# Cross-attention with stationary values on column tiles, separate denominators and full-width reciprocals

## What was changed

The values become the stationary operand: 32 columns (two heads) for each of the four pair chunks, each writing its own 32 partitions of the output, then 128 columns for the chunk of last keys; 256 tokens of `expT` stream. The denominators are sums of the same kind, with stationary ones (`O1`, `O2`) that give each head's denominator on 16 partitions, in a bank of their own and ahead of the sums. VectorE takes the reciprocal of all 512 columns of that bank where it took 32 columns, and multiplies. The result already has channels on partitions, so the four transposes of the quotient go; ScalarE and VectorE split it from SBUF. In the beginning the mask load is one run of bytes per partition where it had one piece per batch and partition, the feed-forward weights are loaded later on another queue, and some preparations move behind the first steps or into the first bodies.

```diff
-            sp.wait_ge(v_0, 1)
-            sp.dma_start(msk8[:, :, 0:J], bass.AP(tensor=mask.tensor, offset=mask.offset, ap=[[0, J], [J, NB], [1, J]])).then_inc(ld_m8, 16)
+            sp.dma_start(msk8[:].rearrange("p b k -> p (b k)"), bass.AP(tensor=mask.tensor, offset=mask.offset, ap=[[0, J], [1, NB * J]])).then_inc(ld_m8, 16)
...
+            def reciprocals(b):
+
+                dve.wait_ge(p_den, b + 1)
+                ge(dve, v_o2, b)
+                vec.reciprocal(rden[:], ps[:, 5, :]).then_inc(v_rd, 1)
+
             def cross_attention(b):
                 dve.wait_ge(p_av, b + 1)
-                av = ps[:, 4:6, 0:2 * NG].rearrange("p t (h i) -> p t h i", i=HD + 1)
-                ge(dve, v_o2, b)
-                vec.reciprocal(rden[:], av[:, :, :, HD]).then_inc(v_rd, 1)
                 dve.wait_ge(v_rd, b + 1)
-                ge(dve, p_o2T, b)
-                vec.tensor_tensor(o2[:].rearrange("p t (h i) -> p t h i", h=H), av[:, :, :, 0:HD],
-                                  rden[:, :, :, None].broadcast_to([P, NT, H, HD]), ALU.mult).then_inc(v_o2, 1)
+                ge(dve, a_o2T, b)
+                vec.tensor_tensor(o2[:], ps[:, 4, :], rden[:], ALU.mult).then_inc(v_o2, 1)
+
+            def low_quotient(b):
+                dve.wait_ge(a_o2T, b + 1)
+                vec.scalar_tensor_tensor(out=o2T[1][:].rearrange("p k n -> p (k n)"), in0=o2[:], scalar=VUP,
+                                         in1=o2T[0][:].rearrange("p k n -> p (k n)"), op0=ALU.mult, op1=ALU.subtract).then_inc(v_o2Tl, 1)
 
...
                 if t_:
+                    reciprocals(b)
                     cross_attention(b)
...
                 if t_:
-                    dve.wait_ge(a_o2T, b + 1)
-                    low(7, o2T, VUP, v_o2Tl)
+                    low_quotient(b)
                 if there(b + 3):
                     aggregate(0, b + 3)
-                if only(b, -2):
+                if only(b, -1):
                     block_scales(0)
+                if only(b, 0):
                     block_scales(1)
...
+            def high_quotient(b):
+
+                act.wait_ge(v_o2, b + 1)
+                ge(act, p_out, b)
+                sc.activation(o2T[0][:].rearrange("p k n -> p (k n)"), o2[:], ACT.Copy, scale=VUP).then_inc(a_o2T, 1)
...
+            def denominators(b, par):
+
+                pe.wait_ge(g_one, b + 1)
+                for g in range(2):
+                    o = slice(g * N, (g + 1) * N)
+                    for j in range(NPAIR):
+                        if g == 0:
+                            pe.wait_ge(a_e, exps_until(b, max(2, 1 + j)))
+                        te.matmul(ps[32 * j:32 * j + 32, 5, o], O1[par][:].rearrange("p a i -> p (a i)"), expT[:, 1 + j, g, :],
+                                  start=True, stop=False)
+                    last = te.matmul(ps[:, 5, o], O2[par][:], expT[:, 0, g, :], start=False, stop=True)
+                last.then_inc(p_den, 1)
+
             def weighted_values(b, par):
 
-                pe.wait_ge(a_e, exps_until(b, 0))
-                for t in range(NT):
-                    for g in range(2):
-                        te.matmul(ps[:, 4 + t, g * NG:(g + 1) * NG], expT[:, 0, g, t * P:(t + 1) * P],
-                                  V2[par][:, g * HG:(g + 1) * HG].rearrange("p h i -> p (h i)"), start=True, stop=False)
-                        for j in range(NPAIR):
-                            if t == 0 and g == 0 and j > 1:
-                                pe.wait_ge(a_e, exps_until(b, 1 + j))
-                            c0 = g * NG + j * 2 * (HD + 1)
-                            last = te.matmul(ps[:, 4 + t, c0:c0 + 2 * (HD + 1)], expT[:, 1 + j, g, t * P:(t + 1) * P],
-                                             V1[par][:, g * NPAIR + j].rearrange("p a i -> p (a i)"), start=False, stop=(j == NPAIR - 1))
+                pe.wait_ge(a_v1, b + 1)
+                pe.wait_ge(v_v2, b + 1)
+                for g in range(2):
+                    o = slice(g * N, (g + 1) * N)
+                    for j in range(NPAIR):
+                        te.matmul(ps[32 * j:32 * j + 32, 4, o], V1[par][:, g * NPAIR + j].rearrange("p a i -> p (a i)"),
+                                  expT[:, 1 + j, g, :], start=True, stop=False)
+                    last = te.matmul(ps[:, 4, o], V2[par][:, g * HG:(g + 1) * HG].rearrange("p h i -> p (h i)"), expT[:, 0, g, :],
+                                     start=False, stop=True)
                 last.then_inc(p_av, 1)
 
...
                 if t_:
-                    pe.wait_ge(a_v1, b + 1)
-                    pe.wait_ge(v_v2, b + 1)
-                    pe.wait_ge(g_one, b + 1)
+                    denominators(b, par)
                     weighted_values(b, par)
...
-                if t_:
-                    pe.wait_ge(v_o2, b + 1)
-                    transpose_tiles(7, o2, p_o2T)
...
                 if s:
                     pe.wait_ge(a_xn[1], b + 2)
+                    ge(pe, v_o2, b + 1)
                     queries(4, 4, xn2T, v_xl[1], b + 2, p_q2)
```

More of the change, by code:

```diff
@@ L112, in attention_phase @@
         A2 = sb("A2", [P, 2], F32)
-        AV1 = sb("AV1", [P, H], F32)
+        AM = sb("AM", [P, 2, HD], F32)
         AUG1 = sb("AUG1", [P, 2, P], BF16)
@@ L122, in attention_phase @@
         bias = sb("bias", [P, D], F32)
-        msk8 = sb("msk8", [J, NB, JP], U8)
+        msk8 = sb("msk8", [J, NB, J], U8)
         hidden = sb("hidden", [J, NB, JP], BF16)
@@ L178, in attention_phase @@
         K2 = [[sb(f"K2{i}_{part}", [P, 2, HG, JB], F16) for part in range(2)] for i in range(2)]
-        V1 = [sb(f"V1{i}", [P, H // 2, 2, HD + 1], F32) for i in range(2)]
-        V2 = [sb(f"V2{i}", [P, H, HD + 1], F32) for i in range(2)]
+        V1 = [sb(f"V1{i}", [P, H // 2, 2, HD], F32) for i in range(2)]
+        O1 = [sb(f"O1{i}", [P, 2, HD], F32) for i in range(2)]
+        V2 = [sb(f"V2{i}", [P, H, HD], F32) for i in range(2)]
+        O2 = [sb(f"O2{i}", [P, P], F32) for i in range(2)]
         q2T = [sb(f"q2T{i}", [P, KC, N], F16) for i in range(2)]
@@ L184, in attention_phase @@
         expT = sb("expT", [P, NCH5, 2, N], F32)
-        rden = sb("rden", [P, NT, H], F32)
-        o2 = sb("o2", [P, NT, D], F32)
+        rden = sb("rden", [P, KC * N], F32)
+        o2 = sb("o2", [P, KC * N], F32)
         o2T = [sb(f"o2T{i}", [P, KC, N], F16) for i in range(2)]
@@ L234, in attention_phase @@
         p_sT, a_e = sem("p_sT"), sem("a_e")
-        p_av, v_rd, v_o2 = sem("p_av"), sem("v_rd"), sem("v_o2")
-        p_o2T, a_o2T = sem("p_o2T"), sem("a_o2T")
+        p_av, p_den, v_rd, v_o2 = sem("p_av"), sem("p_den"), sem("v_rd"), sem("v_o2")
+        a_o2T = sem("a_o2T")
         p_out, v_x2 = sem("p_out"), sem("v_x2")
@@ L264, in pair_heads @@
         def pair_heads(tile, a):
-            return tile[JA * a:JA * (a + 1), :, a, 0:HD]
+            return tile[JA * a:JA * (a + 1), :, a, :]
         def nth(h, par, ahead):
@@ L307, in load_ctx @@
                 sp.dma_start(ctxin[par][:, 0:C], ctx[b]).then_inc(ld_ctx[par], 16)
-            sp.wait_ge(v_0, 2)
+            sp.wait_ge(v_0, 1)
             load_ctx(0, 0)
@@ L316, in _ @@
             load_x(1, 1)
+            for n, (w, tiles) in enumerate(((wgate, FT), (wup, FT), (wdown, KC))):
+                sp.dma_start(W3[:, n, :].rearrange("p (m i) -> p m i", m=tiles), w.rearrange("(m p) i -> p m i", p=P)).then_inc(ld_w3[n], 16)
             load_ctx(1, 1)
@@ L391, in ones_columns @@
                 ge(gp, p_av, b - 1)
-                pool.tensor_tensor(V1[par][:, :, :, HD], AV1[:].rearrange("p (n a) -> p n a", a=2),
-                                   column(VALID1, b)[:, :, None].broadcast_to([P, H // 2, 2]) , ALU.mult)
-                pool.tensor_tensor(V2[par][:, :, HD], HM16[:], column(VALID2, b).broadcast_to([P, H]), ALU.mult).then_inc(g_one, 1)
+                pool.tensor_tensor(O1[par][:].rearrange("p a i -> p (a i)"), AM[:].rearrange("p a i -> p (a i)"),
+                                   column(VALID1, b).broadcast_to([P, 2 * HD]), ALU.mult)
+                pool.tensor_tensor(O2[par][:], BM[:], column(VALID2, b).broadcast_to([P, P]), ALU.mult).then_inc(g_one, 1)
             def picks(b, par):
@@ L410, in _ @@
             pool.iota(down[:], pattern=[[-1, J]], base=J, channel_multiplier=0).then_inc(g_c, 1)
-            gp.wait_ge(v_0, 2)
+            gp.wait_ge(v_0, 1)
             pool.affine_select(out=HM[:], in_=HM[:], compare_op=ALU.is_ge, fill=0.0, base=0,
@@ L426, in _ @@
             picks(0, 0)
[L427 to L433, removed]
@@ L434, in _ @@
-            for g in range(2):
[L435 to L438, removed]
-            for j in range(NPAIR):
-                pool.affine_select(out=a1, in_=a1, compare_op=ALU.not_equal, fill=-1.0, base=-32 * j,
-                                   pattern=[[-2, 2], [-1, 2], [0, JA]], channel_multiplier=1).then_inc(g_c, 1)
-                gp.wait_ge(g_c, 11 + j)
```

(82 more changed lines are left out.)

## The computation

```python
x = x + linear_attention(layernorm(x))
q = (layernorm(x) @ Wq), k = (context @ Wk), v = (context @ Wv)   # split in 16 heads of 16
attn = softmax(where(mask, q @ k.T * 16 ** -0.5, -max), axis=-1)
x = x + (attn @ v) @ Wo
x = x + ffn(layernorm(x))          # weights in 4 bits, activations in 16 bits
```

## Baseline

| | before |
|---|---|
| median of 3 runs | 2510.9 us (2509.61 to 2513.28) |
| profiled execution, its own time | 2512.97 us |
| its span | 2511.3 us |
| TensorE matmul busy | 2424.7 us (97%) |
| VectorE busy | 1984.2 us (79%) |
| granted TensorE clock over the span | 0.99 |
| one batch in the steady part of the attention phase, from one first row maximum (L588) to the next | 800.57 to 822.35 us |
| attention batches | 64 |

### Its profile

The page is one execution under the profiler, slowest core; times in us unless marked ns, Lnnn a source line. Parts: engine busy times, 40 slices in busy tenths (PEclk is TensorE's granted clock), DMA queues, the critical chain, the costliest instruction groups (busy, mean ns, idle before and its releaser), DMA issues. The chain is left out here.

```text
span 2511.3 us, 60211 instructions
## 1 busy us (share of the span) xinstructions
PE 2424.7 (97%) x20538; PEld 1734.6 (69%) x20538; DVE 1984.2 (79%) x3601; ACT 1214.6 (48%) x1934; POOL 801.7 (32%) x1339
## 2 busy tenths in 40 slices
PE   4999999999999999999999889999999899989999
PEld 3888888888888888888888744444444344448888
DVE  5777777777777777777777878888999999986665
ACT  2444444434444444444444357776888744443332
POOL 3444444344444444444444312222545500000000
PEclk9999999999999999999999989999999999999999
DMA  3111111111111111111111047776888799999996
GB/s 98 34 36 40 40 40 36 40 40 36 40 36 40 40 40 36 40 37 40 35 40 41 27 174 264 264 267 216 288 287 289 258 327 304 304 327 336 333 334 250
DMA packets 169871, 361.48 MB, mean 144 GB/s; under 512 B 22315, under 2 KB 62827, under 8 KB 169835
## 3 DMA queue, kind: packets, MB, share of 16 engines
q1 hardware_dynamic: 144139, 290.75, 35.1%
q10 hardware_dynamic: 25696, 70.27, 7.0%
HBM read 184.79 MB, written 176.16 MB: 144 GB/s over the span
## 5 line engine op out<-in xcount | busy, mean ns | idle before, releaser
L1745 PE MATMUL ps<-R,wh 128*128 (+1 forms) x2304 | 699.8, 381 | 9.5 <-DVE R L1438 4.2
L1745 PE MATMUL ps<-R,wl 128*128 (+1 forms) x1152 | 439.1, 381 | 0.0
L1745 PEld LDWEIGHTS ps<-R,wh 128*128 128x128 f16 x2304 | 226.3, 98 | 305.9 <-issue 27.4
L1820 PE MATMUL ps<-wh,R 128*128 128x256 f16 x1536 | 253.7, 274 | 3.7 <-DVE R L1600 3.7
L995 PEld LDWEIGHTS ps<-V,expT 128*128 128x128 f32 x2048 | 249.9, 192 | 0.0
L995 PE MATMUL ps<-V,expT 128*128 128x34 f32 x2048 | 249.8, 267 | 0.0
L1820 PE MATMUL ps<-wl,R 128*128 128x256 f16 x768 | 210.3, 274 | 0.0
L1745 PEld LDWEIGHTS ps<-R,wl 128*128 128x128 f16 x1152 | 113.2, 98 | 129.2 <-issue 2.4
L780 ACT ACTIVATE expT<-ps 128x512 f32<-128x512 f32 x320 | 170.3, 609 | 63.9 <-PE ps L924 63.4
L588 DVE TENSOR_REDUCE mtile<-ps 128x16 bf16<-128x1280 f32 x128 | 190.9, 1491 | 11.7 <-PE ps L899 11.6
L355 POOL TENSOR_TENSOR ve<-mv,epst 128x2 f32<-128x2 f32 x192 | 38.0, 198 | 484.5 <-DVE mv L493 484.5
(11 more groups left out here) (234 smaller groups left out, 5538.8 us busy)
## 6 DMA issues: line engine op xcount, KB each, us to landing
gate_scratch<-gs ACTq DMA_DIRECT2D x96, 512.0 KB, 3.0
product_scratch<-gs SPq DMA_DIRECT2D x96, 512.0 KB, 4.3
R<-product_scratch SPq DMA_DIRECT2D x96, 512.0 KB, 6.5
gf<-gate_scratch SPq DMA_DIRECT2D x48, 512.0 KB, 4.7
gs<-gate_scratch SPq DMA_DIRECT2D x48, 512.0 KB, 4.7
level_scratch<-gz SPq DMA_DIRECT2D x96, 256.0 KB, 3.2
xf<-level_scratch SPq DMA_DIRECT2D x96, 256.0 KB, 3.6
xin<-in_x SPq DMA_DIRECT2D x64, 256.0 KB, 2.6
```

Source lines behind the costliest of these rows:

```text
L1745: last = te.matmul(o, lhs[:, w, col:col + P], tokens(n, k, part), start=(k == 0 and q == 0), stop=(k == KC - 1 and q == 2))
L1820: last = te.matmul(o, lhs[par][:, c0:c0 + P], rhs[:, 2, w0:w0 + D], start=(k == 0 and q == 0), stop=(k == FT - 1 and q == 2))
```

## Expected

TensorE was taken to bound the 21.78 us batch before the change, VectorE after it. The forecast was 2510.9 + 36 (loss over 64 batches) - 13 (gain at the beginning) = 2534 us, range 2512 to 2552.

## Timing with the edit

The edit cost 0.65% of the run time.

The changed kernel takes 2527.57 us (median of 4 runs, 2526.35 to 2527.92) beside 2510.6 us for the kernel before on the same chip: 17.0 us more, a ratio of 1.0065 with a 95% interval of 1.0048 to 1.0082. It is slower, by 0.65%; the two sets of runs do not overlap.

What follows compares the result with a forecast made beforehand.

Steps and rivals of the forecast that it cites:

- The size of the reciprocal: VectorE's reciprocal over 512 columns: estimated at 3.2 us, from 5 to 6 ns a column, so 2.8 us more a batch.
- The chain behind it: VectorE after the reciprocal: low part of the queries' input and low quotient come about 0.5 to 0.6 us later than TensorE needs.
- The loss over all batches: Attention batches: the critical path passes to VectorE, TensorE's saving turns into waiting, and 64 batches lose about 36 us.
- TensorE's saving: Sums and denominators need 3.4 us; with four transposes gone (0.44 us) TensorE saves some 1.4 us a batch.
- The beginning: Start of the kernel: TensorE's first body starts 14 to 16 us earlier, moved block scales take some back; 13 us gained.
- The other side: Wide reciprocal of 2.6 us or less fits VectorE's old slack, nothing lost per batch, 2498 us; chance of faster 0.12.

## Review

### Why the prediction was right, and where it was not

**The main cause.** VectorE's reciprocal over all 512 columns takes 3.35 us where 32 columns took 0.36, in a place where VectorE had less than that to spare (it had waited 1.25 us ahead of the reciprocal and 0.73 us ahead of the low part of the queries' input), so that TensorE waits for VectorE once in every batch and a batch takes 22.21 us instead of 21.78. With the changed kernel's reciprocal cut back to 32 columns, and nothing else altered, it took 2488.85 us instead of 2527.57 and a batch 21.72 us. The prediction named this cause, and the path by which it acts.

**The size of the reciprocal.** Estimated at 3.2 us from the 32-column and 48-column forms; measured 3.35. From 32 to 512 columns it is (3351 - 358) / 480 = 6.2 ns a column, a little above the 5 to 6 ns assumed. The multiplication of the same 512 columns takes 0.69 us in all.

**The chain behind it.** Forecast were, on the time axis of the old trace, a start at 811.4, the quotient at 815.3, the low part of the queries' input at 816.8 and the low quotient at 818.1. The new trace has them at 812.77, 816.90, 818.15 and 819.34; its batch begins 1.47 us later (second row maxima at 802.04 and 800.57), so they are 811.30, 815.43, 816.68 and 817.87 on the old axis. The low quotient comes 0.2 us earlier than forecast, and TensorE doesn't wait for it; it waits for the queries' input alone.

**The loss over all batches.** Forecast 36 us, as 64 times 0.5 to 0.6. The new attention against the old one, with the new beginning in both, cost 35.5 us, but not in that way. In the profiled executions of these two kernels, the 59 batches from the third to the 61st lose 26.1 us, 0.44 each. Another 9.7 us are lost at the ends: 2.2 in the first two batches, 3.2 in the two before the last, 4.3 from the last batch's first row maximum to the feed-forward phase. With the changed kernel's reciprocal cut back to 32 columns 7.5 of these 9.7 us are gone, so most of the loss at the ends is the wide reciprocal's too. In the first and last bodies VectorE also prepares feed-forward weights; that this is why they lose more is read from the program and was not tried by itself. The right total was luck: a loss per batch that was too high made up for ends that were left out.

**The step that failed: TensorE's saving.** The prediction had sums and denominators take 3.4 us instead of 4.42, and TensorE save 1.4 us a batch with the transposes. They take 4.70 us, and with the reciprocal cut back to 32 columns, where TensorE sets the pace, a batch is 0.06 us shorter than before. The estimate let tiles of 32 columns run side by side, which they do (a set of eight tile records gives way to the next such set after 0.45 us, against 0.42 assumed; at the float16 pace of 0.21 us for 512 columns the eight would need 0.85 us one after another), but it took a full matmul at 0.42 us, where two in a row are 0.54 us apart, and it charged nothing for going from tiles to full matmuls and back. The weight loads of a full matmul that follows tiles are preceded by 0.41 us of idle time put down to issue. Placing equal widths next to each other, three changes fewer inside the sums, cut them to 4.26 us; with the 32-column reciprocal this took the kernel from 2488.85 to 2461.68 us, with the 512-column one the kernel stayed at 2529.89. By the Trainium skill, TensorEngine Tiling (Array Packing), section Key Properties, changing the tiling mode drains TensorE; the trace agrees as far as it goes, with 0.56 us for a set of tiles ahead of a full matmul and 0.45 us ahead of another set; that the 0.11 us between them is this draining was not tried apart from the weight loads, which differ too. The miss did no harm to the forecast, since TensorE's time wasn't what a batch waited for.

**The beginning.** Forecast at 13 us: 14 to 16 from the earlier start of the first body, less what the moved block scales take back. With the new beginning alone the kernel took 2492.08 us beside 2511.47, 19.4 us less. The first body starts 14.3 us earlier there (15.09 us, was 29.38; in the changed kernel it is 14.77), and at the feed-forward phase the lead is 14.8 us (1451.46 against 1466.26 us): the moved block scales took back next to nothing. The slow load is in the rows: the sync queue's next issue after the mask load took 14.96 us before, and takes 0.30 us after. The first row is from before, the second from the changed kernel:

```profile
4.82 14.96 SPq L307 DMA_DIRECT2D ctxin<-in_ctx  x1
```

```profile
3.46 0.30 SPq L308 DMA_DIRECT2D ctxin<-in_ctx  x1
```

The mask load was not changed by itself, so its share of the 14.3 us is not shown apart. Some 5 us more came later, where the program is the same (below). The term was too small by about 6 us, and that is nearly all of the 6.4 us between the forecast of 2534 and the measured 2527.57.

**The other side.** The prediction's strongest way to a faster kernel was a wide reciprocal of 2.6 us or less: nothing would be lost per batch, and the gain of the beginning alone would make it 2498 us. With the reciprocal cut to 0.35 us the kernel took 2488.85: the mechanism was right, and the time some 9 us too high, 6 of them by the beginning and 3 by what the new attention then saves TensorE (2492.08 - 2488.85). Where between 0.35 and 3.35 us the loss begins was not tried.

### What to carry to other kernels

Before work moves from one engine to another, count what the receiving engine has to spare at that place, not over the span: VectorE was idle 21% of the time and still had no room for 3 us in the middle of a batch. A reciprocal is paid by the column, so taking it on many copies of a denominator multiplies its price; a layout that spreads a small quantity over a full bank makes the engine that follows pay for the full bank. Column tiles paid here when equal widths stood next to each other (4.26 us for the sums instead of 4.70), and the gain showed only once TensorE was what the others waited for.

### What the runs showed of the hardware that was not expected

**An unchanged phase ran faster.** From its first weight matmul to the end of the span the feed-forward phase takes 1045.0 us before (2511.3 - 1466.26), 1039.2 us with the new beginning alone (2490.7 - 1451.46) and 1039.6 us in the changed kernel (2526.1 - 1486.49), with the same program. The profiled execution of the kernel before was 2.1 us above its median (2512.97 against 2510.9 us), so the difference may belong in part to that one execution. Where it arises can be read from the traces. The first place is the start of that phase, where the granted TensorE clock differs. In windows of 25 us from the first small transpose there (busy us and records of each engine, PEclk, DMA share, GB/s), before and with the new beginning alone:

```profile
1461.03:1486.03 25.00, 20.41 (x81) 8.68 (x82) 16.51 (x20) 13.79 (x13) 2.13 (x1) 0.78 0.49 164
```

```profile
1446.39:1471.39 25.00, 20.41 (x88) 8.96 (x89) 17.98 (x21) 14.74 (x14) 2.13 (x1) 0.86 0.52 187
```

The busy time of TensorE is equal, but 88 matmuls start instead of 81: the mean granted clock is 0.86 instead of 0.78, so less of the window is spent at the lower of the two levels (1.2 GHz; the upper is 2.4 GHz). In the changed kernel it is 0.86 as well, in the changed kernel with equal tile widths next to each other 0.81. The seven matmuls are about 1.5 us at 0.21 us each.

The second place lies some 520 us further on, where TensorE pauses between two stages. When it starts again it had waited 2.18 us for ScalarE before and 1.10 with the new beginning alone, and in the 10 us from there its clock differs (before, then with the new beginning alone):

```profile
2000.41:2010.41 10.00, 10.00 (x39) 4.26 (x40) 8.31 (x8) 4.67 (x5) 2.12 (x1) 0.83 0.55 201
```

```profile
1981.77:1991.77 10.00, 10.00 (x47) 4.58 (x48) 7.94 (x8) 5.53 (x5) 2.11 (x1) 1.00 0.50 193
```

Eight matmuls fewer are about 1.7 us, and with the longer wait 2.8. In the changed kernel the same 10 us show 47 matmuls at 1.00. Some 1.5 of the 5.8 us, and why the clock came back later before, stay open.

**VectorE's operations close up.** When VectorE has a queue of work with nothing to wait for, operations on 512 columns that last 0.67 us each start 0.59 us apart (817.48, 818.07, 818.66 in the changed kernel). The forecast had laid them end to end, which is why it put the low quotient 0.2 us too late.
